# A residual addition on GpSimd, cut into two operations and spread over the steps of a fused convolution kernel

## The chip, the core and the metric

The kernel runs on one core of a Trainium2 chip. Its metric is the time of one execution on the device, in microseconds (us). Five engines work side by side and meet only at semaphores: TensorE (PE, with its weight loads PEld), VectorE (DVE), ScalarE (ACT), GpSimd (POOL) and SyncE (SP), whose queue issues every DMA here. A time of before is the median of three runs.

## What is computed

`x` is 16 images of 96 channels and 128x128 pixels in float32. The kernel returns `x + conv(groupnorm(x))`:

```python
v = _gn(x)                                   # group norm, 32 groups of 3 channels
x_0, x_05, x_1 = v[:, :32], v[:, 32:64], v[:, 64:]
x_0  = 3x3 conv of x_0, weights gated by a small MLP of the channel means
IFRFT = |inverse 2-D fractional Fourier(gated 1x1 mix(fractional Fourier(x_05)))|
x_1  = inverse FFT(gated 1x1 mix(FFT(x_1)))
out  = 3x3 conv of concat(x_0, IFRFT, x_1), 96 channels, + bias
return x + out                               # the residual that this case is about
```

## The kernel before

**Steps.** The work is one long software pipeline of steps `t`. A step handles a strip of 4 rows of an image, so an image has 32 steps (`s = t % 32`) and the 16 images have 512, after a prologue of 36 steps with transforms only. Steps come in batches of 8; `e = s % 8` is the place of a step in its batch, `g8` the batch. Each engine runs its own list, step by step, and waits on semaphores for the others; `steps(FIRST, step)` writes all of it out, so the order on each engine is fixed by hand.

**A step on each engine.** TensorE does the first convolution and the mixes (L756, L765, L776), the transforms of one channel of the next image (L713 to L715, L730 to L741) and a share of the output convolution (`product`, L793), which works on the batch before: two units of 12 matmul groups in most steps and three at e = 3 and e = 7. ScalarE evicts (L971, L1014, L985, L1004, L1007, L978), takes the square root (L994) and normalises (L963). GpSimd adds squares (L1129, `sum_sb`), which ScalarE waits for before L994; then it splits the next channel of the next image into a high and a low part (`split`, L1112 and L1114), which TensorE's L713 of the step after needs; last comes its output operation. VectorE first folds a finished half of the output convolution (`fold_half`, L1356 to L1369), then takes statistics, evicts transforms (L1413 to L1415, L1406), does small work for the next image's weights (at s = 18 to 29), and last computes the six row combinations of the strip (`windows`, L1383 to L1401) once ScalarE's L994 is done.

**Output jobs.** A batch gives three output jobs (`turn` 0, 1, 2). Each has three halves; VectorE folds one half in a step (the three of turn 0 at e = 1, 2, 3, of turn 1 at e = 4, 5, 6, of turn 2 at e = 7, at the end of e = 7 and at e = 0 of the next batch). TensorE may start a half when the half two before it has been folded (`half_free`, in `product`), and the first half of a batch also needs the windows of the batch's last strip. With the last half VectorE finishes rows 2 and 3 of `out4` (L1369, `last_sb`). GpSimd then adds `mid2` to rows 0 and 1 (`combine`, L1074, 128x512 elements) and, a step later, the residual `xres` to all four rows, into `ost` (`finish`, L1084, 128x1024). `px_sb` counts these two for each job. The buffers `out4`, `ost`, `xres` exist twice; VectorE's first fold of a job waits until `finish` of the job two before is done (`slot_free`).

**Output operations before.** e = 0: combine(2); 1: finish(2); 2: none; 3: combine(0); 4: finish(0); 5: none; 6: combine(1); 7: finish(1).

**The DMA queue.** SyncE issues everything in order. In even steps it loads mixes and planes (L511 to L526), pixels (L503), raw channels for the transforms two and three steps on (`load_raw`, L485) and statistics (L467); in every step it stores a channel once ScalarE's L1007 is done (L575, L576). `store_pixels` (L560, two DMAs, 512 KB) and `load_residual` (L551, two DMAs, 512 KB) come at the end of its steps e = 0, 2 and 5.

## Times and profile before

| | us |
|---|---|
| median of 3 runs | 3566.75 (3561.93 to 3567.83) |
| the profiled execution, whole | 3583.25 |
| its span, first to last instruction | 3581.5 |
| TensorE busy | 3396.7 (95%) |
| VectorE busy | 2843.6 (79%) |
| ScalarE busy | 2836.7 (79%) |
| GpSimd busy | 1591.3 (44%) |
| mean granted TensorE clock | 0.984 of full speed |
| DMA engines, share of the span | 89.6% |

The profile is of one execution. Busy time is that of engine instructions; for VectorE and GpSimd an instruction's time includes what it spent held up after it had begun. The trace can be asked for groups of instructions by line, for one line's shortest, median and longest instruction, for waits (who waited for whom), for the order of instructions in time, and for stretches with the clock granted in them.

### The profile page before, as it was taken

The page shows a single profiled execution, that of the slowest core. Times are in us where ns is not written, and L with a number is a line of the kernel's source. Part 1 is how long each engine was busy: PE and PEld are TensorE (multiplying, and loading weights), DVE is VectorE, ACT ScalarE, POOL GpSimd, SP SyncE. Part 2 cuts the span into 40 slices and gives each one's busy share as a digit, 9 for nine tenths or more (in the row PEclk, how much of TensorE's full clock was granted, in tenths as well). Part 3 has the DMA queues.
Part 4 walks back from the last instruction along what each step waited for, and adds up shares of the span by engine and source line. Part 5 has one row for each costly group of instructions (what it writes and reads, how often), then busy time and mean ns, then how long its engine had stood idle before and what let it go on. Part 6 is the DMA issues. An engine that isn't in the chain of part 4 may idle for free.

```text
span 3581.5 us, 131126 instructions
## 1 busy us (share of the span) xinstructions
PE 3396.7 (95%) x48556; PEld 2261.6 (63%) x48556; DVE 2843.6 (79%) x8778; ACT 2836.7 (79%) x6362; POOL 1591.3 (44%) x1928
## 2 busy tenths in 40 slices
PE   4799999999999999999999999999999999999988
PEld 3566666666666666666666666666666666666645
DVE  6588878887887888878878788788888888787776
ACT  2588888888878888888888878788788888888885
POOL 2244444444444444444444444344444444444444
PEclk9999999999999999999999999999999999999999
DMA  6798999989999998998989999899999989989875
GB/s 204 222 261 220 274 234 247 269 226 263 244 243 249 245 259 223 271 238 240 270 221 263 239 248 249 227 258 245 243 248 252 262 220 276 230 216 238 216 187 144
DMA packets 797802, 858.21 MB, mean 240 GB/s; under 512 B 63590, under 2 KB 661300, under 8 KB 797172
## 3 DMA queue, kind: packets, MB, share of 16 engines
q1 hardware_dynamic: 797172, 849.82, 89.6%
q8 instruction: 394, 6.46, 0.8%
q14 instruction: 236, 1.93, 0.2%
HBM read 576.81 MB, written 272.76 MB: 237 GB/s over the span
## 4 chain that ended last, share of the span: by engine, by line
PE 72%; DVE 10%; ACT 9%; issue 5%; SPq 1%; DMA 1%; POOL 0%; ACTq 0%; DVEq 0%; POOLq 0%
PE bank L793 34%; PE bank L756 14%; PE bank L713 3%; PE bank L730 3%; PE bank L731 2%; PE bank L732 2%; PE bank L739 2%; PE bank L740 2%; ACT dr L1014 2%; ACT dr L994 2%; ACT dr L985 2%; DVE tb L1399 2%; PE bank L722 2%; DVE arena L1393 1%; DVE tb L1400 1%
## 5 line engine op out<-in xcount | busy, mean ns | idle before, releaser
L793 PE MATMUL bank<-tb,u 96*32 96x256 f32 x27648 | 1622.5, 383 | 85.2 <-DVE arena L1365 82.0
L793 PEld LDWEIGHTS bank<-tb,u 96*32 96x32 f32 x27648 | 857.3, 109 | 693.9 <-issue 90.6
L1129 POOL TENSOR_TENSOR arena<-arena 64x256 f32<-64x256 f32 x512 | 418.7, 818 | 1481.6 <-ACT arena L971 1396.2
L756 PE MATMUL bank<-arena,cur_w 128*32 128x256 f32 x6144 | 771.9, 386 | 27.7 <-ACT dr L985 13.2
L971 ACT ACTIVATE arena<-bank 64x512 f32<-64x512 f32 x512 | 303.4, 593 | 471.5 <-PE bank L765 469.7
L756 PEld LDWEIGHTS bank<-arena,cur_w 128*32 128x32 f32 x6144 | 368.7, 111 | 304.9 <-issue 62.8
L765 PE MATMUL bank<-arena,cur_freq 101*32 101x256 f32 x4096 | 544.4, 387 | 0.0
L1014 ACT ACTIVATE dr<-bank,b0c 32x256 f32<-32x256 f32 x1024 | 477.9, 467 | 22.2 <-PE bank L756 3.2
L985 ACT ACTIVATE dr<-bank,cur_bf 32x256 f32<-32x256 f32 x1024 | 477.8, 467 | 19.3
L1084 POOL TENSOR_TENSOR arena<-arena 128x1024 f32<-128x1024 f32 (+1 forms) x193 | 462.6, 2397 | 15.1
L994 ACT ACTIVATE dr<-arena 32x256 f32<-32x256 f32 x1024 | 423.9, 414 | 19.1 <-POOL arena L1129 0.8
L1383 DVE SCALAR_TENSOR_TENSOR arena<-dr 96x256 f32<-96x256 f32 x513 | 299.3, 583 | 148.3 <-ACT dr L994 140.9
L1406 DVE TENSOR_TENSOR tlo<-bank,thi 128x256 fp32r<-128x256 f32 x512 | 216.1, 422 | 231.9 <-ACT thi L978 231.1
L1413 DVE COPY arena<-bank 128x128 f32<-128x128 f32 x512 | 145.4, 284 | 293.1 <-PE bank L741 289.8
L1112 POOL CAST xhi<-arena 128x128 fp32r<-128x128 f32 x512 | 198.6, 388 | 323.7 <-DMA arena<-in_x 221.6
L1393 DVE TENSOR_TENSOR arena<-dr 96x384 f32<-96x384 f32 (+1 forms) x513 | 337.3, 657 | 0.0
L776 PE MATMUL bank<-arena,cur_fft 128*32 128x256 f32 x2048 | 316.0, 386 | 0.0
L1074 POOL TENSOR_TENSOR arena<-arena 128x512 f32<-128x512 f32 (+1 forms) x193 | 248.1, 1285 | 125.6 <-DVE arena L1369 116.2
L730 PE MATMUL bank<-ghi,thi 128*128 128x256 f32 x1024 | 294.9, 288 | 7.3 <-DVE tlo L1406 7.3
L963 ACT ACTIVATE arena<-arena,cur_rb 128x256 f32<-128x256 f32 x480 | 288.9, 602 | 12.5
L731 PE MATMUL bank<-glo,thi 128*128 128x256 f32 x1024 | 290.6, 284 | 0.0
L732 PE MATMUL bank<-ghi,tlo 128*128 128x256 f32 x1024 | 290.3, 284 | 0.0
(162 smaller groups left out, 6739.4 us busy)
## 6 DMA issues: line engine op xcount, KB each, us to landing
planes<-arena SPq DMA_DIRECT2D x512, 320.0 KB, 4.5
arena<-planes SPq DMA_DIRECT2D x256, 384.0 KB
stat_raw<-in_x SPq DMA_DIRECT2D x182, 512.0 KB, 5.8
arena<-in_x SPq DMA_DIRECT2D x704, 128.0 KB, 4.7
arena<-in_x SPq DMA_DIRECT2D x176, 384.0 KB, 4.9
out<-arena SPq DMA_DIRECT2D x176, 384.0 KB, 4.2
arena<-in_x SPq DMA_DIRECT2D x256, 256.0 KB, 5.2
arena<-planes SPq DMA_DIRECT2D x256, 256.0 KB
```

Of the source, the lines that this page charges most:

```text
L730: mm(ps_y[:, 0:2 * N], thi[:, part, :], high, start=(part == 0), stop=False)
L731: mm(ps_y[:, 0:2 * N], thi[:, part, :], low_part, start=False, stop=False)
L732: last = mm(ps_y[:, 0:2 * N], tlo[:, part, :], high, start=False, stop=(part == 1))
L756: last = mm(ps_c0[odd * G:(odd + 1) * G, 0:2 * N], cur_w0[n % 2][:, dw, odd, :], here[:, :, dw:dw + N], start=(dw == 0), stop=(dw == 2))
L765: last = mm(ps_mix[(2 + half) * G:(3 + half) * G, part * 2 * N:(part + 1) * 2 * N], cur_freq[n % 2][0:C + NP, part * G:(part + 1) * G], mi ...
L793: last = mm(bank[j * G:(j + 1) * G, w * 2 * N:(w + 1) * 2 * N], u2[:, m, dw, third * G:(third + 1) * G], tb[:, g % 2, m, 2 * quarter:2 * q ...
L985: op = act.activation(dr[2 * G:3 * G, row:row + 2, :], strip(ps_c0[(2 + half) * G:(3 + half) * G, 0:2 * N]), ACT.Identity, bias=cur_bf[n % ...
L994: op = act.activation(dr[G:2 * G, row:row + 2, :], strip(sq[(2 + half) * G:(3 + half) * G, 0, :]), ACT.Sqrt)
L1014: op = act.activation(dr[0:G, k * ROWS + odd:(k + 1) * ROWS:2, :], strip(ps_c0[odd * G:(odd + 1) * G, 0:2 * N]), ACT.Identity, bias=b0c[0: ...
L1084: pool.tensor_tensor(ost[slot].rearrange("p a b c -> p b a c")[cut], out4[slot][cut], xres[slot].rearrange("p a b c -> p b a c")[cut], ALU ...
L1129: pool.tensor_tensor(sq[2 * G:4 * G, 0, :], sq[2 * G:4 * G, 0, :], sq[2 * G:4 * G, 1, :], ALU.add).then_inc(sum_sb, 1)
L1393: tt(dif[0:C, a:z], span(was + 1 + a, z - a), span(was - 1 + a, z - a), ALU.subtract)\
```

## The change

`finish` is cut in two by rows. `finish_lower` adds the residual to rows 2 and 3 and needs only `last_sb`, the loaded residual and the free `ost`; it signals a new semaphore `low_rows`. `finish` adds it to rows 0 and 1 after `combine`. Each is 128x512 elements. The output operations become: e = 0: finish(1) and finish_lower(2); 1: combine(2); 2: finish(2); 3: finish_lower(0); 4: combine(0); 5: finish(0); 6: finish_lower(1); 7: combine(1). On SyncE's queue `store_pixels` and `load_residual` move from the ends of steps e = 0, 2, 5 to the ends of e = 1, 3, 6. After the last step GpSimd has one `finish` and, in each job, one operation more.

```diff
@@ -281,6 +281,7 @@
 
         ch_out = [sem(f"ch_out{i}") for i in range(WAYS)]
         px_out = [sem(f"px_out{i}") for i in range(2)]
+        low_rows = sem("low_rows")
         pl_out = sem("pl_out")
         xh_sb, xs_sb, t_ps, th_sb, tl_sb = (sem(nm) for nm in ("xh_sb", "xs_sb", "t_ps", "th_sb", "tl_sb"))
         ht_ps, ht_sb = sem("ht_ps"), sem("ht_sb")
@@ -614,17 +615,17 @@
                 if t < 0:
                     return
                 g8, e = s // BATCH, s % BATCH
-                if e == 0:
+                if e == 1:
                     if n > 0 or g8 >= 2:
                         store_pixels(n, g8 - 2, 1)
                     if n > 0 or g8 >= 1:
                         load_residual(n, g8 - 1, 0)
-                if e == 2:
+                if e == 3:
                     if n > 0 or g8 >= 2:
                         store_pixels(n, g8 - 2, 2)
                     if n > 0 or g8 >= 1:
                         load_residual(n, g8 - 1, 1)
-                if e == 5 and (n > 0 or g8 >= 1):
+                if e == 6 and (n > 0 or g8 >= 1):
                     store_pixels(n, g8 - 1, 0)
                     load_residual(n, g8 - 1, 2)
 
@@ -1075,33 +1076,44 @@
                                         mid2[slot][p, :, tiles], ALU.add)
                 op.then_inc(px_sb, 1)
 
-            def finish(n, g, turn, edge=False):
-
-                job, slot, cut = job_of(n, g, turn), job_slot(g, turn), cut_of(edge)
-                pool.wait_ge(px_sb, summed(job))
+            def add_residual(slot, edge, rows):
+                p, _, tiles = cut_of(edge)
+                return pool.tensor_tensor(ost[slot].rearrange("p a b c -> p b a c")[p, rows, tiles],
+                                          out4[slot][p, rows, tiles],
+                                          xres[slot].rearrange("p a b c -> p b a c")[p, rows, tiles], ALU.add)
+
+            def finish_lower(n, g, turn, edge=False):
+
+                job, slot = job_of(n, g, turn), job_slot(g, turn)
+                pool.wait_ge(last_sb, done(job))
                 pool.wait_ge(res_in[slot], transfers(n, g, turn) + (16 if edge else transfers_of(g, turn)))
                 pool.wait_ge(px_out[slot], transfers(n, g, turn) + 16)
-                pool.tensor_tensor(ost[slot].rearrange("p a b c -> p b a c")[cut], out4[slot][cut],
-                                   xres[slot].rearrange("p a b c -> p b a c")[cut],
-                                   ALU.add).then_inc(px_sb, 1)
-
-            def output_step(t, last=False):
+                add_residual(slot, edge, slice(2, 4)).then_inc(low_rows, 1)
+
+            def finish(n, g, turn, edge=False):
+
+                job, slot = job_of(n, g, turn), job_slot(g, turn)
+                pool.wait_ge(low_rows, job + 1)
+                pool.wait_ge(px_sb, summed(job))
+                add_residual(slot, edge, slice(0, 2)).then_inc(px_sb, 1)
+
+            def outputs_of(t):
 
                 n, s, _, _ = place(t)
                 g8, e = s // BATCH, s % BATCH
-                todo = ((combine, g8 - 2, 2), (finish, g8 - 2, 2), None, (combine, g8 - 1, 0),
-                        (finish, g8 - 1, 0), None, (combine, g8 - 1, 1), (finish, g8 - 1, 1))
-                if last and todo[e] is None:
-                    e -= 1
-                if todo[e] is not None and (n > 0 or todo[e][1] >= 0):
-                    return todo[e][0], job_of(n, todo[e][1], todo[e][2]), (n, todo[e][1], todo[e][2])
-                return None
+                todo = (((finish, g8 - 2, 1), (finish_lower, g8 - 2, 2)), ((combine, g8 - 2, 2),),
+                        ((finish, g8 - 2, 2),), ((finish_lower, g8 - 1, 0),), ((combine, g8 - 1, 0),),
+                        ((finish, g8 - 1, 0),), ((finish_lower, g8 - 1, 1),), ((combine, g8 - 1, 1),))[e]
+                return [(op, (n, g, turn)) for op, g, turn in todo if n > 0 or g >= 0]
 
             def after_output(t):
 
-                what = output_step(t - 1, last=True) if t > 0 else None
-                if what is not None:
-                    pool.wait_ge(px_sb, summed(what[1]) if what[0] is combine else stored(what[1]))
+                for op, (n, g, turn) in outputs_of(t - 1) if t > 0 else ():
+                    job = job_of(n, g, turn)
+                    if op is finish_lower:
+                        pool.wait_ge(low_rows, job + 1)
+                    else:
+                        pool.wait_ge(px_sb, summed(job) if op is combine else stored(job))
 
             def split(m, c):
 
@@ -1131,20 +1143,22 @@
                 pool.wait_ge(sum_sb, done(t))
                 if ahead is not None:
                     split(*ahead)
-                what = output_step(t)
-                if what is not None:
+                for op, where in outputs_of(t):
                     if ahead is not None:
                         pool.wait_ge(xs_sb, done(t + 1 - FIRST))
-                    what[0](*what[2])
+                    op(*where)
 
             split(0, 0)
             steps(FIRST, step)
+            finish(NS - 1, BATCHES - 2, 1)
             for job in range(job_of(NS - 1, BATCHES - 2, 2), job_of(NS, 0, 0)):
                 g, lap = job // JOBS - (NS - 1) * BATCHES, job % JOBS
                 pool.wait_ge(px_sb, stored(job - 1))
+                finish_lower(NS - 1, g, lap)
                 combine(NS - 1, g, lap)
                 finish(NS - 1, g, lap)
             pool.wait_ge(px_sb, stored(job_of(NS, 0, 0) - 1))
+            finish_lower(NS, 0, 0, edge=True)
             combine(NS, 0, 0, edge=True)
             finish(NS, 0, 0, edge=True)
 
```

## Rows read from the trace of the kernel before

**Rows 1.** The page, section 1: busy time, share, instructions by engine.

```profile
PE 3396.7 (95%) x48556; PEld 2261.6 (63%) x48556; DVE 2843.6 (79%) x8778; ACT 2836.7 (79%) x6362; POOL 1591.3 (44%) x1928
```

**Rows 2.** Waits of TensorE, whole span: total us, times, longest us.

```profile
PE bank L793 <- DVE arena L1365: 82.0, 57, 3.5
...
PE bank L713 <- POOL xlo L1114: 15.7, 8, 5.9
```

**Rows 3.** Groups by shape, GpSimd: count, busy us, mean ns, idle before.

```profile
L1084 POOL TENSOR_TENSOR arena<-arena 128x1024 f32<-128x1024 f32 x192 | 461.3, 2403 | 15.0
...
L1074 POOL TENSOR_TENSOR arena<-arena 128x512 f32<-128x512 f32 x192 | 247.3, 1288 | 125.1 <-DVE arena L1369 115.7
```

**Rows 4.** Single lines of VectorE: shortest, median and longest instruction in ns.

```profile
L1400 DVE SCALAR_TENSOR_TENSOR tb<-arena x513: 273/281/2468, 171.1 to 3548.7; 96x128 f32<-96x128 f32 x171
...
L1365 DVE SCALAR_TENSOR_TENSOR arena<-bank,arena x386: 277/408/415, 212.8 to 3574.2; 128x256 f32<-128x256 f32 x192, 96x128 f32<-96x128 f32 x1
```

**Rows 5.** Timeline, image 6, steps s = 27, 28: start, length (us), [idle before].

```profile
1630.76 1.29 POOL L1074 TENSOR_TENSOR arena<-arena 128x512 f32<-128x512 f32 x1 [1.91 <-DVE arena L1369]
...
1635.73 2.40 POOL L1084 TENSOR_TENSOR arena<-arena 128x1024 f32<-128x1024 f32 x1
...
1635.86 2.43 DVE L1400 SCALAR_TENSOR_TENSOR tb<-arena 96x128 f32<-96x128 f32 x1
...
1638.75 0.41 DVE L1365 SCALAR_TENSOR_TENSOR arena<-bank,arena 128x256 f32<-128x256 f32 x1
...
1639.21 2.79 PE L793 MATMUL bank<-tb,u 96*32 96x256 f32 x24 [2.98 <-DVE arena L1365]
```

**Rows 6.** Stretches: length, busy us by engine, then the granted clock, DMA share, GB/s.

```profile
1638.50:1645.50 7.00, 6.29 (x52) 3.19 (x53) 6.44 (x24) 1.49 (x3) 0.73 (x1) 0.53 0.28 93
...
988.00:998.00 10.00, 8.86 (x111) 5.44 (x115) 8.68 (x36) 4.89 (x12) 1.71 (x3) 0.83 0.36 108
...
3155.50:3162.50 7.00, 6.50 (x95) 4.31 (x99) 6.02 (x26) 3.93 (x10) 2.02 (x3) 1.00 0.06 16
...
3460.00:3466.00 6.00, 5.75 (x76) 3.19 (x80) 4.38 (x13) 0.34 (x1) 0.00 (x0) 0.72 0.85 225
```

**Rows 7.** Timeline, TensorE at step s = 28 of images 0 and 13.

```profile
342.86 1.51 PE L793 MATMUL bank<-tb,u 96*32 96x256 f32 x12 [3.08 <-DVE arena L1365]
...
3156.00 0.85 PE L793 MATMUL bank<-tb,u 96*32 96x256 f32 x12 [2.84 <-DVE arena L1365]
```

**Rows 8.** Timeline, steps s = 7, 8 of image 6, then s = 8 of image 14.

```profile
1498.55 2.70 POOL L1084 TENSOR_TENSOR arena<-arena 128x1024 f32<-128x1024 f32 x1
...
1503.79 2.80 PE L793 MATMUL bank<-tb,u 96*32 96x256 f32 x48 [0.99 <-DVE arena L1365]
...
3233.99 2.37 PE L793 MATMUL bank<-tb,u 96*32 96x256 f32 x40 [0.62 <-DVE arena L1365]
```

**Rows 9.** A stretch from s = 24 to s = 27, columns: PE, PEld, DVE, ACT, POOL.

```profile
1605.80:1630.90 25.10, 24.01 (x350) 16.63 (x346) 21.84 (x68) 24.34 (x51) 10.79 (x16) 1.00 0.93 261
```

**Rows 10.** Timeline, image 15, steps s = 15: GpSimd, then TensorE.

```profile
3456.77 2.40 POOL L1084 TENSOR_TENSOR arena<-arena 128x1024 f32<-128x1024 f32 x1
...
3460.24 4.01 PE L793 MATMUL bank<-tb,u 96*32 96x256 f32 x48 [3.44 <-DVE arena L1365]
```

**Rows 11.** Timeline, SyncE's queue and GpSimd, s = 21 to 26 of image 6.

```profile
1589.77 1.70 SPq L551 DMA_DIRECT2D arena<-in_x  x2
...
1602.67 0.29 POOL L1112 CAST xhi<-arena 128x128 fp32r<-128x128 f32 x1 [3.46 <-DMA arena<-in_x]
...
1617.86 0.52 SPq L511 DMA_DIRECT2D arena<-in_x  x1
```

**Rows 12.** The page, section 6: DMA issues, count, KB each, median us to landing.

```profile
arena<-in_x SPq DMA_DIRECT2D x176, 384.0 KB, 4.9
```

**Rows 13.** Timeline, the end: the last full job and the last 96-row one.

```profile
3573.93 2.35 POOL L1084 TENSOR_TENSOR arena<-arena 128x1024 f32<-128x1024 f32 x1
...
3577.52 1.26 POOL L1084 TENSOR_TENSOR arena<-arena 96x512 f32<-96x512 f32 x1
```

## The prediction

> **What bounds the kernel now.** I read the page's first section, then the waits, then stretches of the timeline at the longest waits. TensorE is busy 95% of the span [rows 1], so a change on GpSimd can matter only where TensorE waits. The waits of TensorE name one large cause: 57 waits before L793, 82.0 us in all, for the fold L1365 on VectorE; waits for GpSimd's own result, L713 on `xlo`, come to 15.7 us [rows 2]. So the question is why VectorE is late, although it has idle time elsewhere. Its single lines say so: L1400, which reads two SBUF operands, takes 281 ns at the median and up to 2468 ns, while L1365, which has one operand in PSUM, never takes more than 415 ns [rows 4]. In the timeline the long L1400 begins 0.13 us after GpSimd's L1084 and ends with it (1638.29 against 1638.13) [rows 5]. VectorE's operations with two SBUF inputs are held up until the GpSimd operation in front ends. Behind this L1400 stand L1401, the fold L1364/L1365, and behind the fold TensorE, idle for 2.98 us [rows 5].
>
> By the Trainium skill, "SBUF — State Buffer", section "SBUF: two separate sides", the pair of ports that the two engines share is locked for a whole instruction by whichever starts first. What the rows show agrees. The same rule also speaks against the change: three operations a job instead of two are three chances to lock VectorE out, and a lock after a lock can hold the same strip twice. That is part of the range below.
>
> **Where TensorE waits.** (a) At step s = 28 of images 0 to 13, 14 waits of 2.8 to 3.1 us; first and last stand in [rows 7]. At s = 27 VectorE does extra weight work for the next image, is late, and then meets the L1084 of e = 4. After 13 of them the granted clock fell to half (1.2 GHz of 2.4): for about 6.8 us nine times (0.53 over 7 us) and about 3.4 us four times (0.83 over 10 us) [rows 6]. After the shortest, 2.84 us in image 13, it stayed at 1.00 [rows 6, 7]. (b) At s = 8, 12 waits of about 0.99 us, and at s = 16 five of some 0.5 us: the L1084 of e = 7 runs into the windows that the next batch needs [rows 8]. At s = 24 the same wait costs nothing: ScalarE is busy 24.34 of the 25.10 us that follow, and sets their length [rows 9]. (c) In image 15, which has no transforms, three waits of 3.4 us at e = 7, each with about 3.4 us at half clock after it (0.72 over 6 us), and a shorter one [rows 6, 10].
>
> **The change, part by part.** *Cutting the operation.* 192 of 2403 ns become 384 of the kind of L1074, 1288 ns [rows 3]: GpSimd is busy 192 x (2576 - 2403) = 33 us longer, which 44% busy hides [rows 1]. The longest lock falls from 2.40 to 1.29 us. At s = 28 the operation is now combine(0), which would end at 1637.02 in place of 1638.13 [rows 5]: 1.1 us earlier. In (b) and (c) the operation at e = 7 becomes combine(1), also 1.1 us shorter.
>
> *Moving the stores and residual loads on SyncE's queue.* Today they lie ahead of the loads of step e = 6, and after the change ahead of those of e = 2 and e = 4 instead. They take about 3 us: at s = 22 (e = 6) the loads start when L551 ends, at 1591.5, and the raw channels that they end with are ready 11.2 us later, when GpSimd had waited 3.46 us for them [rows 11]. That late split is also why the L1084 of e = 7 runs into the windows. After the change e = 6 is free of it, so combine(1) at e = 7 starts early, in VectorE's PSUM work, and the waits of (b) should go entirely. But e = 2 now has it. At s = 26 the loads start at 1617.86 [rows 11]; with 3.3 us in front and 10.3 to 11.2 us to landing, the split of s = 27 comes at 1631.4 to 1632.3 and finish_lower(0) some 0.9 us later, at 1632.3 to 1633.2, where combine(0) ran at 1630.76 [rows 5]. It then locks VectorE out of the extra weight work for up to 1.3 us, while the shorter combine(0) behind it gives 1.1 us back. Bounds for (a): 1.1 us a wait gained if the late split is harmless, 0.2 us lost if all of it lands on VectorE; I take 0.6 us gained, since part of the lock falls on VectorE's PSUM work. At e = 5 finish(0) comes behind a late split too and can lock the windows for up to 1.29 us; the fold after them then ends about 0.5 us before TensorE needs it. Free in most steps, nothing to 15 us in all; I take 5 us.
>
> *Waits that are added.* finish_lower waits for the residual two or three steps after its load is issued, where finish had four or five. Two steps are 12 us; 3 us of issuing and 4.9 us to land [rows 12] fit. Behind this wait on GpSimd stands the next step's L1129, and behind that ScalarE's L994. VectorE's first fold of a job waits for finish(1), now at e = 0, not needed before e = 1; three microseconds are left. The tail has one operation more in each of the last two jobs, 1288 x 2 against 2350 ns and, for the 96-row one, twice some 0.7 against 1.26 us [rows 13]: 0.4 us lost.
>
> **The sum, against the profiled 3583.25 us.** (a) waits: 14 x 0.6 = 8.4 us. (a) clock: the wait falls from 3.0 to about 2.4 us, below the 2.84 us after which the clock held; 6.8 us at half cost 0.47 x 7 = 3.3 us and 3.4 us cost 0.17 x 10 = 1.7 us, so 9 x 3.3 + 4 x 1.7 = 36.5 us, of which TensorE was busy nine tenths [rows 6], 33 us. (b) 12 x 0.99 + 5 x 0.5 = 14.4 us. (c) 4 x 1.1 + 3 x 1.7 = 9.5 us. Less 5 and 0.4 us: 60 us. That gives 3523 us for a profiled execution. The median of the runs lies 16.5 us lower than the profiled one; the same 60 us off it is 3507 us, -1.7%.
>
> **The rivals.**
>
> *The clock still falls (3541 us).* If the late split at s = 27 eats the gain of the shorter lock, waits at s = 28 stay near 3 us. What is left is (b), (c) and the part of (a): 60 - 33 - 1.7 us, about 25 us. For it: only one wait of 14 escaped the drop, and by only 0.1 to 0.2 us. Against: two effects, shorter lock and earlier VectorE, both point down.
>
> *Nothing moves (3567 us).* The locks are only redistributed: 9 operations of 1.29 us in a batch are 11.6 us of lock in place of 11.1 us, and new short waits at e = 4 and e = 6 take what e = 0 gives back. For it: VectorE's idle time is small at s = 24 to 28. Against: in most steps VectorE has 2 us of PSUM work and waiting between the split and the windows, which hides 1.3 us but not 2.4 us.
>
> *Slower: the raw channels arrive too late (3583 us).* At e = 2 and e = 4 the raw loads now queue behind 1 MB of stores and residual loads. At e = 6 today this makes the split end about 0.7 to 1 us before L713 needs it, and TensorE waits little (15.7 us in all) [rows 2]. If the two new places see a landing 1.5 us later than e = 6 does, TensorE waits 0.6 us in each: 128 x 0.6 = 77 us against the 60 gained, 17 us slower. It decides from 0.5 us a place. For it: the next step after e = 4 is a short one. Against: SyncE gains the longer step e = 3 ahead of it.
>
> *It does not do what it says.* If the two-row operation cost more than 1.29 us through its strided rows, locks stay long. The 128x1024 form has the same strides at 2.35 ns an element, the contiguous one 2.5 [rows 3]; not likely, and in the last case.
>
> **How the numbers follow.** Forecast 0.47 (3490 to 3522), clock still falls 0.28 (3525 to 3556), nothing moves 0.11 (3560 to 3574), slower 0.14 (3575 to 3600). The upper end reaches through most of the third case: 3488 to 3566 leaves out about 0.2. What a measurement of this kernel tells from no change is about 0.2%, 7 us. Faster by more: 0.77; within: 0.10; slower: 0.13.
>
> **What would show it.** In the profile after: L1084 at about 1290 ns; the longest L1400 near 1.4 us; the wait of L793 for L1365 well below 82 us, none at s = 8; waits at s = 28 of 2.0 to 2.6 us and the clock at 1.00 behind them; GpSimd's L1112 waiting for DMA at e = 3 and 5 and no longer at e = 7. Wrong it would be if L713 waits for `xlo` for tens of us, if the clock still halves once an image, or if finish_lower waits for the residual.

## The result

| | before | after |
|---|---|---|
| median of the runs compared | 3566.75 us (3561.93 to 3571.77, 5 runs) | 3542.48 us (3541.40 to 3551.37, 5 runs) |
| profiled execution | 3583.25 us, span 3581.5 us, granted clock 0.984 | 3541.40 us, span 3539.6 us, granted clock 0.989 |

The ratio is 0.9934, 95% interval 0.9917 to 0.9950: 0.66% or 24 us faster. The forecast was 60 us faster (3507 us). The sign is right and 3542 us lies in the range of 3488 to 3566 us, but the time is that of the first rival, "the clock still falls" (3541 us).

### The profile after

Section 1 of the page answers to [rows 1]: busy time, share, instructions by engine.

```profile
PE 3381.0 (96%) x48556; PEld 2241.5 (63%) x48556; DVE 2847.1 (80%) x8778; ACT 2837.1 (80%) x6362; POOL 1630.2 (46%) x2121
```

The waits of TensorE, then one of GpSimd, answer to [rows 2] (total us, times, longest us). Lines have moved: L1365 is L1379, L1357 is L1371, L793 is L794, L713 is L714, L756 is L757, L1112 is L1124, L1114 is L1126, L1074 is L1075, L1084 is L1081.

```profile
PE bank L794 <- DVE arena L1379: 49.4, 26, 3.0
PE bank L714 <- POOL xlo L1126: 16.8, 13, 5.9
...
PE bank L794 <- DVE arena L1371: 7.7, 8, 1.4
...
PE bank L757 <- issue: 1.0, 1, 1.0
```

The groups of GpSimd by shape (count, busy us, mean ns, idle before) answer to [rows 3].

```profile
L1081 POOL TENSOR_TENSOR arena<-arena 128x512 f32<-128x512 f32 x384 | 500.1, 1309 | 87.5 <-DVE arena L1383 65.4
L1075 POOL TENSOR_TENSOR arena<-arena 128x512 f32<-128x512 f32 x192 | 248.9, 1297 | 14.7
```

A single line of VectorE (shortest, median, longest ns) answers to the first of [rows 4].

```profile
L1414 DVE SCALAR_TENSOR_TENSOR tb<-arena x513: 274/282/1375, 168.8 to 3506.5; 96x128 f32<-96x128 f32 x171
```

The small operations cost what was forecast (1309 and 1297 ns against 1290), and the longest L1414 fell with them, from 2468 to 1375 ns. The wait for the fold went from 82.0 to 49.4 us. A wait that the prediction did not use, L757 behind "issue" (8.0 us, 7 times before), is down to 1.0 us.

The place that matters most is again s = 27 and 28 of image 6. The timeline below answers to [rows 5]: start, length (us), and the idle time before.

```profile
1617.94 0.29 POOL L1124 CAST xhi<-arena 128x128 fp32r<-128x128 f32 x1 [3.23 <-DMA arena<-in_x]
1618.31 0.47 POOL L1126 TENSOR_TENSOR xlo<-arena,xhi 128x128 fp32r<-128x128 f32 x1
1618.86 1.34 POOL L1081 TENSOR_TENSOR arena<-arena 128x512 f32<-128x512 f32 x1
1619.09 1.15 DVE L1261 TENSOR_TENSOR new_freq<-gates 32x32 f32<-32x32 f32 x1
...
1621.98 1.34 POOL L1075 TENSOR_TENSOR arena<-arena 128x512 f32<-128x512 f32 x1
1622.11 1.77 DVE L1407 TENSOR_TENSOR arena<-dr 96x512 f32<-96x512 f32 x1
...
1625.28 0.41 DVE L1379 SCALAR_TENSOR_TENSOR arena<-bank,arena 128x256 f32<-128x256 f32 x1
...
1625.74 1.65 PE L794 MATMUL bank<-tb,u 96*32 96x256 f32 x24 [2.75 <-DVE arena L1379]
```

GpSimd's split waits 3.23 us for the raw channels, its new operation finish_lower(0) therefore starts at 1618.86, and an operation of the weight mixing on 32x32 numbers (L1261) takes 1.15 us because it begins behind it. Combine(0) then holds one operation of the windows (L1407). Two short locks in a row cost VectorE almost what the one long lock cost, and TensorE waits 2.75 us in place of 2.98.

Stretches of the trace after answer to [rows 6]: length, busy us by engine, granted clock, DMA share, GB/s. The first is image 6, the second image 0.

```profile
1625.50:1632.50 7.00, 6.76 (x71) 4.15 (x75) 5.97 (x23) 2.85 (x7) 1.84 (x4) 0.76 1.05 243
342.00:349.00 7.00, 7.00 (x63) 3.89 (x55) 5.00 (x20) 2.85 (x6) 2.00 (x4) 0.65 0.77 190
```

Behind these waits the clock still falls to its lower level (1.2 GHz) for part of the stretch, in 12 of 14 images against 13 before. The falls are more often the short ones: 3.4 us long eight times and 6.8 us four times, where it was four and nine times before. Image 6 is one of 14: together the waits are 37.0 us, against 42.7 us before, so a wait is 0.41 us shorter in the mean (0.49 us in e12, the changed kernel run again).

### Where the 24 us came from

The starts of the first L757 (L756 before) of each step give the length of a step. Means over images 1 to 14, in us:

| step | before | after | difference x images |
|---|---|---|---|
| s = 0 | 6.52 | 6.29 | -3.1 |
| s = 8 and s = 16 | 6.80, 6.17 | 5.97, 5.97 | -14.5 |
| s = 14 | 5.96 | 6.41 | +6.3 |
| s = 24, 25, 26 together | 19.07 | 18.95 | -1.7 |
| s = 28, 29, 30 together | 23.04 | 22.34 | -9.8 |
| s = 31 | 7.92 | 7.29 | -8.8 |
| image 15 and tail, whole | 203.0 | 195.2 | -7.8 |

That is -39 of the 41.9 us between the two profiled executions. The 3.1 us at s = 0 are one image: in the execution before, a late wait at the end of image 9 was followed by a fall of the clock of 6.8 us. The medians are only 24 us apart because the profiled execution of before was not typical: over the 59 runs of that kernel beside the experiments the granted clock has a mean of 0.9874 (0.985 to 0.991), and in the profiled one 0.984. The difference of 0.0034, times 3570 us, is some 12 us.

### The profile page after: what moved, and what is told of

Its sections match the earlier page's. It is cut to its first block, busy times and chain, and to the rows that moved or that the text cites. A ratio compares the mean times of both kernels' runs of the same rounds, so it can differ in the third digit from the quotient of the medians.

```text
span 3539.6 us, 131571 instructions
## 1 busy us (share of the span) xinstructions
PE 3381.0 (96%) x48556; PEld 2241.5 (63%) x48556; DVE 2847.1 (80%) x8778; ACT 2837.1 (80%) x6362; POOL 1630.2 (46%) x2121
## 4 chain that ended last, share of the span: by engine, by line
PE 74%; ACT 8%; DVE 7%; issue 4%; DMA 3%; SPq 3%; POOL 0%; ACTq 0%; DVEq 0%; POOLq 0%
PE bank L794 34%; PE bank L757 14%; PE bank L714 4%; DMA arena<-in_x 3%; PE bank L731 3%; PE bank L732 3%; PE bank L733 3%; PE bank L740 2%; PE bank L741 2%; PE bank L723 2%; ACT dr L1015 2%; ACT dr L986 2%; PE bank L716 1%; PE bank L715 1%; ACT dr L995 1%
## 5 line engine op out<-in xcount | busy, mean ns | idle before, releaser
L794 PE MATMUL bank<-tb,u 96*32 96x256 f32 x27648 | 1613.2, 382 | 58.5 <-DVE arena L1379 49.4
L794 PEld LDWEIGHTS bank<-tb,u 96*32 96x32 f32 x27648 | 845.3, 109 | 669.5 <-issue 82.9
L1141 POOL TENSOR_TENSOR arena<-arena 64x256 f32<-64x256 f32 x512 | 437.3, 854 | 1269.8 <-ACT arena L972 1230.7
L757 PE MATMUL bank<-arena,cur_w 128*32 128x256 f32 x6144 | 767.0, 384 | 24.7 <-ACT dr L986 15.2
L757 PEld LDWEIGHTS bank<-arena,cur_w 128*32 128x32 f32 x6144 | 362.7, 111 | 305.8 <-issue 59.1
L1081 POOL TENSOR_TENSOR arena<-arena 128x512 f32<-128x512 f32 (+1 forms) x386 | 501.5, 1306 | 88.1 <-DVE arena L1383 65.8
L1124 POOL CAST xhi<-arena 128x128 fp32r<-128x128 f32 x512 | 178.9, 349 | 492.7 <-DMA arena<-in_x 391.2
L1397 DVE SCALAR_TENSOR_TENSOR arena<-dr 96x256 f32<-96x256 f32 x513 | 277.1, 540 | 157.4 <-ACT dr L995 153.7
L1407 DVE TENSOR_TENSOR arena<-dr 96x384 f32<-96x384 f32 (+1 forms) x513 | 333.6, 650 | 0.0
L1008 ACT ACTIVATE arena<-bank 128x384 f32<-128x384 f32 x512 | 248.9, 486 | 33.8 <-PE bank L742 32.1
```

Source lines behind the costliest of these rows:

```text
L757: last = mm(ps_c0[odd * G:(odd + 1) * G, 0:2 * N], cur_w0[n % 2][:, dw, odd, :], here[:, :, dw:dw + N], start=(dw == 0), stop=(dw == 2))
L794: last = mm(bank[j * G:(j + 1) * G, w * 2 * N:(w + 1) * 2 * N], u2[:, m, dw, third * G:(third + 1) * G], tb[:, g % 2, m, 2 * quarter:2 * q ...
L1081: return pool.tensor_tensor(ost[slot].rearrange("p a b c -> p b a c")[p, rows, tiles], out4[slot][p, rows, tiles], xres[slot].rearrange("p ...
L1141: pool.tensor_tensor(sq[2 * G:4 * G, 0, :], sq[2 * G:4 * G, 0, :], sq[2 * G:4 * G, 1, :], ALU.add).then_inc(sum_sb, 1)
L1407: tt(dif[0:C, a:z], span(was + 1 + a, z - a), span(was - 1 + a, z - a), ALU.subtract)\
```

## The experiments

All were timed in 5 rounds beside the kernel before (3569 to 3571 us on those chips). The two theories:

- **Late split.** The stores moved to odd steps make the split late at s = 27, and finish_lower(0) then lands in the weight mixing. With the queue as it was, the wait at s = 28 would be about 1 us shorter than before, not 0.2 us as in image 6 (0.4 us in the mean).
- **Clock.** More than half the gain forecast was the clock, and a shorter wait is still followed by half clock in most images. Only where the wait is nearly gone does the clock hold in all of them.

The last two columns are read from one profiled execution of each kernel.

| kernel | median us | ratio (95%) | mean clock | waits at s = 28, us | images with half clock behind it |
|---|---|---|---|---|---|
| before (22 runs beside e1 to e4) | 3569.39 | | 0.9874 | 2.8 to 3.1 | 13 |
| after | 3542.48 | 0.9934 (0.9917 to 0.9950) | 0.988 | 2.3 to 3.0, one 1.4 | 12 |
| e12 (after, repeated) | 3541.41 | 0.9923 (0.9905 to 0.9941) | 0.9887 | 2.3 to 3.0, one 1.6, one 0.6 | 13 |
| e1 | 3533.97 | 0.9896 (0.9878 to 0.9915) | 0.9914 | 2.0 | 9 |
| e2 | 3521.83 | 0.9857 (0.9837 to 0.9877) | 0.9912 | 2.0 | 10 |
| e10 | 3519.54 | 0.9862 (0.9840 to 0.9885) | 0.9912 | 2.0 | 8 |
| e3 | 3563.05 | 0.9975 (0.9959 to 0.9992) | 0.9867 | 3.3 to 4.1, one 2.2 | 14 |
| e4 | 3566.36 | 0.9989 (0.9978 to 1.0000) | 0.9873 | 3.0 to 3.3 | 12 |
| e8 | 3558.34 | 0.9963 (0.9949 to 0.9977) | 0.9838 | 2.7 to 3.1 | 13 |
| e11 | 3517.62 | 0.9856 (0.9838 to 0.9874) | 0.994 | 1.2 to 2.0, none in two images | 3 |
| e7 | 3503.21 | 0.9810 (0.9787 to 0.9833) | 0.9935 | 0.4 to 2.0, none in two images | 5 |
| e9 | 3511.82 | 0.9840 (0.9821 to 0.9860) | 0.9922 | none; 1.5 to 1.8 at s = 31 | 9, behind s = 31 |
| e6 | 3488.71 | 0.9764 (0.9745 to 0.9783) | 0.996 | 0.9 | 0 |
| e5 | 3473.16 | 0.9724 (0.9705 to 0.9742) | 0.9968 | none | 0 |

### Each half of the change alone

**e3: only the queue moved.** The kernel before, with the stores and residual loads at the steps of the changed kernel.

```diff
-                if e == 0:
+                if e == 1:
...
-                if e == 2:
+                if e == 3:
...
-                if e == 5 and (n > 0 or g8 >= 1):
+                if e == 6 and (n > 0 or g8 >= 1):
```

> The kernel before, with the stores and residual loads moved to e = 1, 3 and 6 and nothing else. Theory A: the late split leaves e = 6, so the waits at s = 8 and 16 go (14 us gained), but at s = 27 combine(0) comes late and the 2.40 us operation follows, so the wait at s = 28 grows to 3.3 us or more, clock halved every time: 3552 to 3568 us. Rival C (the gain of the change is the queue's move alone, and the cut adds nothing): 3540 to 3546 us, as the changed kernel.

3563.05 us, 6 us off the runs beside it. The waits at s = 8 and 16 are gone, as in the changed kernel. But at s = 28 twelve of the 14 are now 3.8 to 4.1 us, here TensorE in the timeline of image 6:

```profile
1635.73 2.67 PE L793 MATMUL bank<-tb,u 96*32 96x256 f32 x24 [3.80 <-DVE arena L1365]
```

So the late split makes the wait at s = 28 of the old order longer: the 14 waits add up to 52.9 us in place of 42.7, and these 10 us take back most of what s = 8 and 16 give.

**e4: only the cut.** The kernel before, with the residual sum in two operations one behind the other.

```diff
+                p, _, tiles = cut
+                for rows in (slice(2, 4), slice(0, 2)):
+                    op = pool.tensor_tensor(ost[slot].rearrange("p a b c -> p b a c")[p, rows, tiles], ...)
+                op.then_inc(px_sb, 1)
```

> The kernel before, with the residual added by two operations of 128x512 right behind each other in the same step, at e = 1, 4 and 7; the queue as before. It tells what the cut is worth without the spreading. If one VectorE operation slips in between the two and the rest waits for the second: VectorE is free only some 0.1 to 0.2 us later than before, TensorE's waits at s = 28 stay at 3 us, 3560 to 3572 us. If the lock's single length is what counts: VectorE gets through in the gap with several operations and the waits at s = 28 fall by 1.1 us, 3520 to 3545 us.

3566.36 us, hardly a difference that can be told (ratio 0.9989, up to 1.0000). The first of TensorE's waits is as good as unchanged:

```profile
PE bank L793 <- DVE arena L1368: 78.3, 56, 3.7
```

The timeline of image 6, the end of s = 27 and the wait of s = 28, all engines:

```profile
1624.56 2.61 POOL L1086 TENSOR_TENSOR arena<-arena 128x512 f32<-128x512 f32 x2
1624.69 1.35 DVE L1403 SCALAR_TENSOR_TENSOR tb<-arena 96x128 f32<-96x128 f32 x1
1625.96 1.35 DVE L1404 SCALAR_TENSOR_TENSOR tb<-arena 96x128 f32<-96x128 f32 x1
...
1628.03 2.18 PE L793 MATMUL bank<-tb,u 96*32 96x256 f32 x24 [2.99 <-DVE arena L1368]
```

The row of GpSimd stands for both operations. VectorE gets exactly one operation through between them (L1403 ends, L1404 starts and is held again), so two operations of 0.28 us take 2.62 us. Shorter locks help only if something that VectorE needs lies between them. What GpSimd's operations bring to the change comes from spreading the pieces over steps, not from cutting.

**e8: only one store later.** The kernel before, with the store of e = 5 at e = 6.

```diff
-                if e == 5 and (n > 0 or g8 >= 1):
+                if e == 6 and (n > 0 or g8 >= 1):
```

> The kernel before with one line changed: the store of turn 0 and the residual load of turn 2 at e = 6 in place of e = 5. GpSimd's operations stay as before (one of 128x1024). Theory A: the late split at e = 7 goes, and with it the waits at s = 8 and 16 (14 us) and the late planes of the next image at s = 31 (about 9 us); the wait of 3 us at s = 28 with its half-speed clock stays. About 3545 us, as good as the whole change. Rival (the gain of the change came from the cut): 3560 us or above.

3558.34 us, about 13 us faster where 3545 us was expected. The waits at s = 8, 16 and before L756 at s = 31 are gone (the first row of the waits: 62.5 us, 27 times, against 82.0, 57 times). GpSimd's waits for raw channels fell to 52.0 us (40 times). At s = 28 nothing changes, and the clock is lower than in the kernel before (0.9838 against 0.9874, which is some 13 us). So this one edit holds the 14 us of s = 8 and 16 and the 9 us of s = 31, and part of it goes back through the clock. The two profiled executions, which have the same clock (0.984), are 24 us apart (3583.25 and 3559.51 us). Why the clock is lower here in all 12 runs was not settled. TensorE in the timeline of image 6, s = 28:

```profile
1623.08 2.79 PE L793 MATMUL bank<-tb,u 96*32 96x256 f32 x24 [3.07 <-DVE arena L1365]
```

The stretch behind this wait is at the lower level nearly throughout (clock 0.51):

```profile
1622.80:1629.80 7.00, 6.72 (x55) 3.62 (x56) 6.01 (x23) 1.89 (x4) 0.94 (x2) 0.51 0.29 96
```

### The changed kernel with other places for the stores

**e1: stores where they were** (the reverse of the diff of e3, in the changed kernel).

> The changed kernel, with its stores and residual loads on SyncE's queue at e = 0, 2 and 5 again, as in the kernel before; GpSimd's operations as changed. Theory A (the loads behind the moved stores land late at e = 2 and hold finish_lower back into VectorE's extra work at s = 27, which eats the gain of the shorter lock at s = 28): the split of s = 27 no longer waits for a DMA, the wait of TensorE at s = 28 falls from about 2.9 to about 2.0 us, the clock stays at full speed after most of them, and a little of the wait at s = 8 comes back, because e = 6 is late again but its operation is 1.29 us; about 3515 us. Theory B (what counts is GpSimd's total time of holding VectorE up, wherever it lies, and the late landings don't matter): within 5 us of the changed kernel, 3537 to 3548 us, with waits at s = 28 near 2.9 us.

3533.97 us, 8 us faster than the changed kernel, where 3515 us was expected: the clock still falls behind 9 of the 14 waits. Every wait at s = 28 is 2.0 us, not 2.3 to 3.0: the full gain of the shorter lock (3.07 to 2.00 us), once the split is on time. At e = 7 the split is as late as before (14 waits for raw channels of 2.0 to 4.3 us at s = 7), and yet the waits at s = 8 and 16 are gone in images 1 to 14, because what follows the split is now combine(1) with 1.3 us. So for these waits the spreading alone is enough, as the moved stores alone are in e3 and e8. But the weight planes of the next image are late again at s = 31. Two of TensorE's waits:

```profile
PE bank L794 <- DVE arena L1379: 39.6, 23, 2.3
...
PE bank L757 <- issue: 12.9, 11, 2.5
```

**e2: stores at e = 0, 2 and 6**, the even steps, where the next loads are not yet wanted.

```diff
-                if e == 1:
+                if e == 0:
...
-                if e == 3:
+                if e == 2:
```

> The changed kernel, with stores and residual loads at e = 0, 2 and 6: only in even steps, behind the loads of the step and never ahead of them. Theory A: no late split at all in a batch (GpSimd's waits for DMA fall from 391 us to below 100 us), waits at s = 28 near 2.0 us, none at s = 8, 14 or 16, clock mostly full: about 3500 us. Theory B: 3537 to 3548 us, as the changed kernel. If stores that wait for an operation of the same step (e = 0 and 2) held the queue up, the channel stores behind them would make it slower than the changed kernel.

3521.83 us, 21 us faster than the changed kernel and 22 us short of the 3500 us expected, again for the clock; the waits of L757 behind "issue" are absent, and GpSimd waits 57.5 us for raw channels (37 times) against 391.2 (140 times) in the changed kernel. Waits of GpSimd and of TensorE:

```profile
POOL xhi L1124 <- DMA arena<-in_x: 57.5, 37, 5.3
...
PE bank L794 <- DVE arena L1379: 40.1, 24, 2.3
```

The timeline of image 6 at the same place: combine(0) holds one operation of VectorE, and TensorE waits 2.00 us.

```profile
1612.48 1.40 POOL L1075 TENSOR_TENSOR arena<-arena 128x512 f32<-128x512 f32 x1
1612.67 1.49 DVE L1413 SCALAR_TENSOR_TENSOR tb<-arena 96x256 f32<-96x256 f32 x1
...
1615.29 1.50 PE L794 MATMUL bank<-tb,u 96*32 96x256 f32 x24 [2.00 <-DVE arena L1379]
```

Two stretches, the first behind the wait of image 5, the second around and behind that of image 6:

```profile
1402.60:1406.00 3.40, 3.19 (x32) 1.58 (x36) 3.35 (x15) 0.12 (x1) 0.00 (x0) 0.52 1.05 277
...
1612.00:1620.00 8.00, 6.00 (x90) 3.75 (x83) 7.95 (x28) 5.30 (x14) 3.27 (x3) 1.00 0.81 199
```

They carry the verdict on the clock: the two images have a wait of 2.00 us at the same place. Behind the one the clock is at 0.52 for 3.4 us, behind the other it holds at 1.00. Ten images of 14 go the first way. The same run gives the price of a fall: steps s = 28 to 31 together take 27.7 us in the four images without one, 29.3 us with one of 3.4 us (seven images) and 30.8 us with one of 6.8 us (three), so 1.6 and 3.2 us.

**e10: stores at e = 0, 3 and 6.** It tells which of the two moves matters.

> The changed kernel with the stores and residual loads of e = 1 at e = 0, those at e = 3 and 6 as changed. It parts the two late splits of the change. Theory A: the one behind e = 1 does the harm at s = 28 (wait 2.3 in place of 2.9 us, clock falls somewhat less: 12 to 18 us), the one behind e = 3 makes L714 wait for xlo at s = 14 (6 us), which stays: 3524 to 3532 us. If the place of e = 1 is not what matters: 3537 to 3548 us.

3519.54 us, the same as e2. So only the move from e = 1 back to e = 0 counts: it is the one ahead of the loads at s = 26, and with it the split of s = 27 is on time. The split of s = 13 stays late (3.3 us of waiting in the median), but the short waits of L714 at s = 14 shrink, from 7 times, 5.0 us in all, to 2 times 0.46 us.

**e12: the changed kernel again**, on another chip, as a measure of how firm differences are.

> The changed kernel itself, run again beside e11, so that the two stand on one chip: 3538 to 3548 us by every theory, mean granted clock 0.988, and clock drops after 11 to 14 of the 14 waits at s = 28.

3541.41 us against 3542.48 before: 1 us apart.

### What is left of the wait at s = 28

**e5: no weight mixing at s = 27.** e2 without it; from image 1 on the gated weights are not mixed.

```diff
+                if q > 0:
+                    link(q, tt(angle[:, :], gates[:, 0:1], gates[:, 1:2], ALU.add))
+                    tt(new_freq[0:G, 0:1], gates[0:G, 0:1], gates[0:G, 1:2], ALU.add).then_inc(link_sb, 1)
+                    return
```

> The kernel e2_stores_even with VectorE's weight mixing at s = 27 (one 128x256 operation and six of 32x32, about 1.4 us) cut to two tiny operations for the images after the first; this leaves out the mixing of their gated weights. It prices the wait at s = 28 and tests what the clock does. Theory A (the wait of 2.3 us at s = 28 is VectorE's lateness, and it is what makes the clock fall): the wait falls to about 1 us or below, the drops of the clock after it vanish, 14 x 1.3 + some 20 us less than e2: about 3483 us. Theory D (the drops come once an image whatever the wait): the drops stay, only 14 x 1.3 = 18 us less: about 3504 us.

3473.16 us: 49 us below e2, with no wait at s = 28 and no half clock behind it in any image. This is what s = 28 is worth in all: 14 x 2 us of waiting, and about 20 us of clock (0.9968 - 0.9912 of 3520 us).

**e6: no GpSimd operation at e = 4.** e2 with combine(0) at e = 5, and finish(0) and finish_lower(1) both at e = 6.

```diff
-                        ((finish, g8 - 2, 2),), ((finish_lower, g8 - 1, 0),), ((combine, g8 - 1, 0),),
-                        ((finish, g8 - 1, 0),), ((finish_lower, g8 - 1, 1),), ((combine, g8 - 1, 1),))[e]
+                        ((finish, g8 - 2, 2),), ((finish_lower, g8 - 1, 0),), (), ((combine, g8 - 1, 0),),
+                        ((finish, g8 - 1, 0), (finish_lower, g8 - 1, 1)), ((combine, g8 - 1, 1),))[e]
```

> The kernel e2_stores_even with no output operation at e = 4: combine(0) at e = 5, finish(0) and finish_lower(1) both at e = 6. Theory A: at s = 28 VectorE is no longer held up by combine(0) for 1.05 us, the wait there falls from 2.3 to 1.2 us (15 us in 14 images), the clock falls less often (up to 20 us more); two operations in a row at e = 6 hold the windows up to 1 us, inside VectorE's slack: 3487 to 3507 us. Theory B (only the total time of holding up counts): 3517 to 3526 us.

3488.71 us, the fastest kernel that computes everything: 2.36% below the kernel before (interval 2.17 to 2.55%), 54 us below the changed one. The first of TensorE's waits by VectorE's fold:

```profile
PE bank L794 <- DVE arena L1379: 23.5, 23, 2.4
```

The timeline of image 6 at the same place:

```profile
1594.04 0.78 POOL L1126 TENSOR_TENSOR xlo<-arena,xhi 128x128 fp32r<-128x128 f32 x1
...
1595.09 0.41 DVE L1413 SCALAR_TENSOR_TENSOR tb<-arena 96x256 f32<-96x256 f32 x1
...
1596.16 0.41 DVE L1379 SCALAR_TENSOR_TENSOR arena<-bank,arena 128x256 f32<-128x256 f32 x1
...
1596.63 1.50 PE L794 MATMUL bank<-tb,u 96*32 96x256 f32 x24 [0.92 <-DVE arena L1379]
```

The stretch around it, with the clock at 1.00:

```profile
1593.00:1603.00 10.00, 9.09 (x131) 5.92 (x133) 9.95 (x35) 8.28 (x21) 4.67 (x7) 1.00 0.82 206
```

After the split there is no further GpSimd operation before the fold; L1413 takes 0.41 us where it took 1.49 in e2. The wait is 0.92 us and the clock holds, in all 14 images. Against e2: 14 x 1.1 = 15 us of waits and (0.9960 - 0.9912) x 3520 = 17 us of clock, 32 of the 33 us measured.

**e11: the same edit in the changed kernel**, stores left at e = 1, 3 and 6.

> The changed kernel, its queue as changed, with no output operation at e = 4 (combine(0) at e = 5, finish(0) and finish_lower(1) at e = 6): the step that e6 adds to e2, here on top of the late splits. Theory A: the wait at s = 28 falls by about 1.1 us from 2.75 to some 1.7 us, which is still long enough for the clock to fall after more than half of them, as the 1.9 us waits of e9 were; 15 us for the waits and 3 to 8 us for the clock off the changed kernel: 3518 to 3526 us. If the two effects were not separate (the shorter queue delay being what keeps the clock up), 3530 us or more; if the clock stayed up below 2 us, 3505 us.

3517.62 us. The clock falls behind 3 of 12 waits of 1.2 to 2.0 us, not behind more than half of them as Theory A had it (and the waits of e9 that it names are 1.6 us long). The two edits stand in a square: changed 3542, with even stores 3522, with no operation at e = 4 3518, with both 3489. They roughly add up (-20 and -24 alone, -53 together; the 9 us more are within the intervals of some 7 us a ratio), so the late split and the operation at e = 4 are two separate costs.

**e9: the mixing two steps later.** e6 with the weight mixing at s = 29 to 31.

```diff
-            PIECES - EARLY + j for j in range(12))
+            PIECES - EARLY + j + 2 * (j > 8) for j in range(12))
```

> The kernel e6_no_operation_at_e4 with VectorE's weight mixing, the steps after it and their sums moved from s = 27, 28, 29 to s = 29, 30, 31, nothing left out. Theory A: VectorE has caught up by then, the last 1.2 us wait at s = 28 goes in 14 images (16 us): about 3472 us. If VectorE is as late at s = 29 as at s = 27, the wait only moves: 3485 to 3492 us.

3511.82 us, 23 us slower than e6, outside both expectations. The wait at s = 28 is gone, and one of about 1.6 us has appeared at s = 31 in images 0 to 13, longer by 10 us in all than the waits of 0.92 us that went; the clock (0.9922 against 0.9960) is the other 13 us. Here is TensorE in the timeline of image 6:

```profile
1626.56 2.80 PE L794 MATMUL bank<-tb,u 96*32 96x256 f32 x48 [1.56 <-DVE arena L1379]
```

Stretches behind this wait in images 1 and 6:

```profile
567.20:570.60 3.40, 3.40 (x44) 1.82 (x40) 3.34 (x14) 0.00 (x0) 0.00 (x0) 0.62 1.07 312
...
1628.60:1632.00 3.40, 3.40 (x51) 2.18 (x44) 3.37 (x12) 1.65 (x4) 0.84 (x2) 1.00 1.07 245
```

The clock fell behind it in 9 images (image 1: 0.62) and held in the others (image 6: 1.00).

**e7: narrow residual.** The changed kernel, with the residual added in 16 of 128 columns only; the other seven eighths are left out.

```diff
+                few = slice(0, N // 8)
-                return pool.tensor_tensor(ost[slot].rearrange("p a b c -> p b a c")[p, rows, tiles], ...)
+                return pool.tensor_tensor(ost[slot].rearrange("p a b c -> p b a c")[p, rows, tiles, few], ...)
```

> The changed kernel, with both residual operations cut to 16 of 128 columns, so that 7/8 of the residual and of the output are left out; combine and all DMAs as they are. Theory A: the late split at s = 27 stays (GpSimd still waits for the DMA), but what followed it no longer locks VectorE out, so the wait at s = 28 is that of e2, about 2.3 us, set by combine(0) alone; the waits of L714 for xlo at s = 14 stay. About 3525 us. If the late split itself cost time beyond the lock, it would stay near 3542 us; if the residual's locks cost time elsewhere too, it would go well below 3520 us.

3503.21 us, below the 3525 us expected. Summed over the trace, what VectorE's operations take beyond the median of their line and shape while a residual operation overlaps them falls from some 163 us in the changed kernel (180 in the kernel before) to 23 us; VectorE's busy time falls with it, from 2847.1 to 2653.7 us. Combine is still whole, so waits of 0.4 to 2.0 us stay at s = 28 in 12 images. Nearly all of the residual's locking taken away is worth 39 us. e11 keeps as much of it (162 us) and only puts it in other steps, which is worth 25 us; e6, with the split on time as well, has 54 us.

## Why the prediction was right, and where it was wrong

The direction came out, the size did not: 24 us for 60. The step that failed is the clock term.

**The mechanism: right.** L1081 takes 1309 ns, and the longest L1414 1375 ns. e4 and e7 show the lock from both ends: one VectorE operation passes between two locks, and without those of the residual VectorE is 193 us less busy. By the Trainium skill, "SBUF — State Buffer", section "SBUF: two separate sides", whoever starts first holds the pair of ports for its whole instruction; the two rows of 1.35 us in e4 agree, and add that a second operation behind the first gives VectorE one turn.

**(b) s = 8 and 16: right.** 14.4 us forecast, 14.5 us in the steps. Either half of the change brings it alone: the store of e = 5 put after the loads of e = 6 does in e3 and e8, the operations spread on the old queue do in e1. The cut in place (e4) brings 4.5 us of it.

**s = 24: right.** Its step is 0.52 us shorter and the two behind it 0.41 us longer: ScalarE sets the length of this stretch [rows 9].

**(c) image 15: right in sum.** 9.5 us forecast, 7.8 us measured, but of other parts: steps s = 7 and 15 are 4.1 and 3.6 us shorter, more than the 2.8 us each that was summed, and s = 6, 14, 22 and 30 are 1.0 to 1.5 us longer each.

**Late splits: right place, wrong size in two steps.** The late splits moved from e = 7 to e = 3 and 5. In the median GpSimd waits 3.2 us for raw channels at s = 27, 3.6 to 3.8 us at s = 3, 11 and 19, 2.9 and 3.9 us at s = 5 and 13; at e = 7 eleven waits of 1.7 us or less are left of 58. Of the bounds 1.1 us gained and 0.2 us lost per wait at s = 28, I took 0.6; it is 0.41 us in the mean and 0.23 us in image 6. The term is 14 x 0.6 = 8.4 us forecast against 5.7 us measured (6.8 us in e12). What was off is "part of the lock falls on VectorE's PSUM work": in image 6 finish_lower(0) met the mixing, which works in SBUF alone (L1261, 1.15 us). Without the late split the gain is 1.06 us (e1, e2 and e10), so it ate 0.65 us a wait. The 5 us set aside for e = 5 turned up elsewhere: TensorE waits at s = 14 for `xlo`, 7 times 0.46 to 1.06 us, and the step is 6.3 us longer over the 14 images. This is the "slower" rival at a twelfth of its size.

**The clock term: the step that failed.** 33 of the 60 us rested on "the wait falls from 3.0 to about 2.4 us, below the 2.84 us after which the clock held". That was one wait of one image, read as a bound. In the changed kernel 12 of 14 waits are followed by half clock, one of 2.26 us among them, and one of 2.85 us is not; in e2 it is 10 of 14 waits of 2.00 us, in e9 9 of 14 of 1.5 to 1.8 us. In e4 two waits of 3.1 us are not followed by it. Of the kernels with waits at s = 28 only e6, where they are 0.92 us, has no fall behind them. The prediction's own sign of being wrong, "if the clock still halves once an image", came true. The price of a fall was right: 1.7 and 3.3 us forecast, 1.6 and 3.2 us in e2. The number of falls was wrong. By the clock of the runs (0.9874 before, 0.988 after, 0.9887 in e12) all the clock terms together, the 5.1 us of image 15 included, are worth 2 to 5 us, where 38 us were forecast. Had the prediction treated the clock as uncertain per wait, the forecast would have been its rival.

**The rival that gave the time: partly luck.** "The clock still falls" had 25 us left, and 24 us were measured. But it ties the falls to the late split, and e1 and e2 have 9 and 10 of them with the split on time; it has neither the gain at s = 31 nor the loss at s = 14; and its 25 us hold 5 us of clock in image 15. These differences about cancel.

**The base: a smaller error.** The falls of the clock were counted in one profiled execution with a clock of 0.984, and the sum was then taken off a median of runs that have 0.9874. Even with the mechanism right, some 12 us of clock was counted that the median run does not lose.

**Not foreseen: s = 31.** The store of e = 5 put behind the loads lets the next image's weight planes be issued earlier, and the waits of L756 behind "issue" are all but gone (8.0 to 1.0 us): about 9 us in the profiled pair, and the 3 us at s = 0. The row stood in the same view as [rows 2], and I had not asked what is queued behind that store on SyncE. It more than makes up for the loss at s = 14. The row of before:

```profile
PE bank L756 <- issue: 8.0, 7, 3.6
```

**Waits that are added, and the tail: right.** The groups row of L1081 names no residual load (of the 87.5 us before it, 65.4 are put down to VectorE's L1383), and nothing in the tail stands out.

## To carry to other kernels

Cutting a GpSimd operation that locks VectorE out gains next to nothing by itself (e4); what counts is that none of its pieces lies where VectorE is late, and a step free of GpSimd work there was worth 24 to 33 us, as much as the whole change or more. Before a store is moved along a queue, list what is then behind it: here the store moved from e = 0 to 1 cost 22 us (e10), and the one moved from e = 5 to 6 gained 12 to 13 (e2 against e1, and e8). A price for the clock is taken from how many waits of each length were followed by the lower level, over several kernels or runs, and never from the one wait after which it held.

## What the runs showed of the hardware

**Short waits and the clock.** Waits of TensorE of the same length, at the same place of the program, are followed by half clock in some images and not in others (e2: 10 of 14, all of 2.00 us). Length is not all of it either: 1.5 to 1.8 us in e9 (s = 31) brought 9 falls in 14, and 1.2 to 2.0 us in e11 (s = 28) 3 in 12. In image 15, three waits of 2.4 us (s = 6, 14, 22) were each followed by a fall in e11 and none of them in e6 and e9. What decides it stays open. By the Trainium skill, "TensorE: Matmul & The Clock Gate", section "Part 1: The HAM clock gate (the "warmup" mystery)", the point where the clock changes shifts with where the work happens to fall against a counter that does not start with the kernel. The two images of e2 agree with that; no run here shows the counter.

**VectorE's busy time says little on its own.** e8 has 2734.6 us of it and takes 3558 us, e11 has 2898.9 us and takes 3518 us. Time held up counts as busy, and whether it costs anything depends on the step in which it falls.
